# Two waits of one instruction in the other order, and a tile's matmuls dealt out over ten slots instead of nine

**Profile.** How to read it: one execution, slowest core, us unless ns; L and a number is a source line. 1 busy time by engine, 2 the same in 40 slices (tenths; PEclk the granted TensorE clock), 3 DMA queues, 4 the chain that set the end, 5 groups by cost and what they waited for, 6 DMA issues and landing times.

```text
span 752.2 us, 41925 instructions; the slowest of 8 cores (747.4 to 752.2 us)
## 1 busy us (share of the span) xinstructions
PE 608.8 (81%) x15947; PEld 526.6 (70%) x15947; DVE 588.6 (78%) x3793; ACT 294.4 (39%) x1638; POOL 365.9 (49%) x1557
## 2 busy tenths in 40 slices
PE   5766895578989889888888889999998888988733
PEld 1333474467888788787787888888888877887621
DVE  3887675888888888887787788877777888887645
ACT  2333512334645335534343344443334433433221
POOL 2344257555555555555555555545545555552030
PEclk9655755555555555555555555555555555555555
DMA  7920000000000000000000000000000000000000
GB/s 184 303 76 2 1 1 1 3 3 5 5 4 5 4 4 5 4 5 4 4 5 5 4 4 4 5 3 5 4 5 5 4 5 4 4 3 12 2 1 7
DMA packets 5038, 13.48 MB, mean 18 GB/s; under 512 B 1116, under 2 KB 2468, under 8 KB 4708
## 3 DMA queue, kind: packets, MB, share of 16 engines
q1 hardware_dynamic: 4836, 10.80, 5.0%
HBM read 10.53 MB, written 0.26 MB: 14 GB/s over the span
## 4 chain that ended last, share of the span: by engine, by line
DVE 37%; PE 30%; issue 9%; ACT 5%; POOL 1%; DVEq 1%; POOLq 0%
PE s_ps L1291 12%; PE s_ps L1310 7%; DVE r_rec L1509 7%; DVE r_rec L1501 5%; DVE r_rec L1493 5%; DVE r_th_mid L1487 4%; ACT r_th L1186 4%; PE s_ps L1380 2%; DVE r_rec L1520 2%; DVE c_e L1554 2%; DVE r_rec L1513 2%; PE s_ps L1930 2%; PE s_ps L1281 1%; PE s_ps L1419 1%; DVE c_n_in L1544 1%
## 5 line engine op out<-in xcount | busy, mean ns | idle before, releaser
L1291 PE MATMUL s_ps<-r_th,w_c_mid 128*128 128x2 bf16 x2048 | 178.1, 171 | 64.0 <-ACT r_th L1186 62.2
L1186 ACT ACTIVATE r_th<-r_rec 128x4 f32<-128x4 f32 x512 | 105.9, 207 | 267.9 <-DVE r_rec L1509 259.4
L1291 PEld LDWEIGHTS s_ps<-r_th,w_c_mid 128*128 128x128 bf16 x2048 | 136.7, 105 | 92.8 <-ACT r_th L1186 88.7
L1291 PE MATMUL s_ps<-r_th,w_c_hi 128*128 128x2 bf16 x2048 | 166.9, 165 | 0.0
L1129 POOL TENSOR_TENSOR r_scaled<-r_coef,r_rec 128x8 f32<-128x8 f32 x512 | 104.0, 203 | 108.9 <-DVE r_rec L1501 96.9
L1310 PE MATMUL s_ps<-hidden,w_hh_hi 128*128 128x2 bf16 x1536 | 145.6, 165 | 3.0 <-DVE hidden L1526 2.9
L1142 POOL TENSOR_TENSOR r_rec<-r_scaled,r_rec 128x8 f32<-128x8 f32 x512 | 108.4, 212 | 75.9 <-DVE r_rec L1509 27.0
L1310 PE MATMUL s_ps<-hidden,w_hh_mid 128*128 128x2 bf16 x1536 | 145.3, 165 | 0.0
L1291 PEld LDWEIGHTS s_ps<-r_th,w_c_hi 128*128 128x128 bf16 x2048 | 142.4, 108 | 0.2
L1310 PE MATMUL s_ps<-c_h_mid,w_hh_hi 128*128 128x2 bf16 x1536 | 134.6, 165 | 0.0
L1291 PE MATMUL s_ps<-r_th_mid,w_c_hi 128*128 128x2 bf16 x2048 | 126.8, 166 | 1.4 <-DVE r_th_mid L1487 0.8
(11 more groups left out here) (336 smaller groups left out, 1575.3 us busy)
## 6 DMA issues: line engine op xcount, KB each, us to landing
l_w<-in_w_gate_up SPq DMA_DIRECT2D x1, 1408.0 KB, 20.2
g_w_f<-in_gate_w SPq DMA_DIRECT2D x1, 768.0 KB, 8.6
g_w_f<-in_up_w SPq DMA_DIRECT2D x1, 768.0 KB, 10.2
g_w_f<-in_down_w SPq DMA_DIRECT2D x1, 768.0 KB, 12.2
g_ih<-in_w_ih SPq DMA_DIRECT2D x1, 768.0 KB, 13.2
c_w<-in_w_hh SPq DMA_DIRECT2D x1, 768.0 KB, 15.3
l_qkv<-in_w_qkv SPq DMA_DIRECT2D x1, 768.0 KB, 22.1
l_w<-in_w_down SPq DMA_DIRECT2D x1, 704.0 KB, 21.6
```

Of the source, the lines that this page charges most:

```text
L1186: nc.scalar.activation(th[:], q, ACT.Tanh).then_inc(tanh_ready, 1)
L1291: return nc.tensor.matmul(out[:, n * B:(n + 1) * B], w[:, m, n * P:(n + 1) * P], x[:, m], start=False, stop=True, skip_group_check=True)
```

**Timings so far.**

| what | before |
|---|---|
| time, median of 3 runs | 750.79 us (750.31 to 751.37) |
| span of the profiled execution, slowest core | 752.2 us |
| spans of the eight cores | 747.4 to 752.2 us |
| PE busy | 608.8 us (81%) |
| DVE busy | 588.6 us (78%) |
| POOL busy | 365.9 us (49%) |
| ACT busy | 294.4 us (39%) |
| chain that ended last, by engine | DVE 37%, PE 30%, issue 9%, ACT 5% |

**Reference program.**

```python
def _derivative(q, p, drive, coupling, bias):
    i_couple = jnp.tanh(q) @ coupling.T
    dq = q - q ** 3 / 3.0 - p + drive + i_couple + bias
    dp = EPSILON * (q + ALPHA - BETA * p)
...
dq1, dp1 = _derivative(q, p, drive, coupling, bias)
dq2, dp2 = _derivative(q + 0.5 * DT * dq1, p + 0.5 * DT * dp1, drive, coupling, bias)
dq3, dp3 = _derivative(q + 0.5 * DT * dq2, p + 0.5 * DT * dp2, drive, coupling, bias)
dq4, dp4 = _derivative(q + DT * dq3, p + DT * dp3, drive, coupling, bias)
q_next = q + DT / 6.0 * (dq1 + 2 * dq2 + 2 * dq3 + dq4)
...
gate = jax.nn.silu(_quantized_matmul(x, gate_w, gate_scale))
up = _quantized_matmul(x, up_w, up_scale)
return _quantized_matmul(gate * up, down_w, down_scale)
...
gi = x @ W_ih + b_ih
gh = h @ W_hh + b_hh
...
h_new = (1.0 - z) * n + z * h
```

**Patch.** In functions of the scan that have two or three waits ahead of an instruction, the order of the waits is turned. The matmuls of a tile are dealt out as 9, 9, 9, 21, 9, 15, 6, 6, 9, 21 instead of 12, 12, 12, 12, 12, 12, 6, 12, 24. The inputs' biases start at slot 8 instead of 9; the input products that read only the high part of x come first, and those that read its rest last. The gate's scaling moves from slot 2 to 3, its tanh from 3 to 4, and the list of busy slots that the last layers keep out of is written out.

```diff
--- before.py
+++ after.py
@@ -750,7 +750,7 @@
 TILES = S // TILE
 DRIVE_STEPS, FILL_STEPS = 32, 4
 
-TILE_SLOTS = {at: 0 for at in range(4 * TILE_LAG)} | {0: 12, 1: 12, 2: 12, 3: 12, 6: 12, 7: 12, 9: 6, 10: 12, 11: 24}
+TILE_SLOTS = {at: 0 for at in range(4 * TILE_LAG)} | {0: 9, 1: 9, 2: 9, 3: 21, 6: 9, 7: 15, 8: 6, 9: 6, 10: 9, 11: 21}
 
 
 SCAN_COLUMNS = {"osc_bias": 2, "start": 2 * B, "gate_s": FF0 // P, "up_s": FF0 // P, "down_s": 2, "b_ih": 6, "b_hh": 6}
@@ -841,7 +841,7 @@
 
     gaps = {("pe", "dve"): 2, ("pool", "dve"): 2, ("dve", "pe"): 0, ("act", "pe"): 0}
 
-    busy = {at for at, matmuls in TILE_SLOTS.items() if matmuls > (12 if at % 4 == 3 else 0)}
+    busy = {0, 1, 2, 3, 11}
 
 
     tight, tight_for_wide = (0,), (0, 2)
@@ -1127,18 +1127,17 @@
                 if t or i:
                     pool.wait_ge(terms_ready, 4 * t + i)
                 TT(scaled[:], coef[:, i], h_i, ALU.mult).then_inc(scaled_ready, 1)
-                pool.wait_ge(scaled_ready, 4 * t + i + 1)
-
                 if i == 0:
                     if t > 0:
                         pool.wait_ge(clipped, t)
                     q_pair = rec[:, row(t), q_at(0), :].unsqueeze(1).broadcast_to([P, 2, W])
                 else:
-                    pool.wait_ge(state_ready, 4 * t + i)
                     if i == 3:
                         pool.wait_ge(third_ready, t + 1)
+                    pool.wait_ge(state_ready, 4 * t + i)
                     first = THIRD if i == 3 else q_at(0)
                     q_pair = rec[:, row(t), first:q_at(i) + 1:q_at(i) - first, :]
+                pool.wait_ge(scaled_ready, 4 * t + i + 1)
                 TT(rec[:, row(t), base_at(i):base_at(i) + 2, :], scaled[:], q_pair, ALU.add).then_inc(terms_ready, 1)
                 if i == 1:
                     if t > 0:
@@ -1258,7 +1257,7 @@
                                          scale=0.5).then_inc(t_z_ready, 1)
 
             def gated(tile, at):
-                if at == 3:
+                if at == 4:
                     act.wait_ge(gate_ready, tile + 1)
                     nc.scalar.activation(gth[:].rearrange("p c n -> p (c n)"), gate[:].rearrange("p c n -> p (c n)"),
                                          ACT.Tanh).then_inc(th_ready, 1)
@@ -1274,9 +1273,9 @@
 
                 steps = slice(group * FILL_STEPS, (group + 1) * FILL_STEPS)
                 at = group * FILL_STEPS % DRIVE_STEPS * 4 * W
-                pe.wait_ge(drive_ready, 4 * (group * FILL_STEPS // DRIVE_STEPS) + 4)
                 if group > 0:
                     pe.wait_ge(state_ready, 4 * FILL_STEPS * group)
+                pe.wait_ge(drive_ready, 4 * (group * FILL_STEPS // DRIVE_STEPS) + 4)
                 for n, d in enumerate((drive_hi, drive_mid, drive_lo)):
                     nc.tensor.matmul(ps[:, FIELD_BANK, at:at + 4 * W * FILL_STEPS], ident[:],
                                      d[:, steps, :].unsqueeze(2).broadcast_to([P, FILL_STEPS, 4, W]),
@@ -1410,21 +1409,25 @@
                                          b_parts[:, part, at:at + 4].unsqueeze(2).broadcast_to([P, 4, N]),
                                          start=part == 0, stop=True, skip_group_check=True)
                         yield
-                pe.wait_ge(x_mid_ready, tile + 1)
-                for c in range(6):
-                    out = gates_of(RZ_BANK, tile)[:, c] if c < 4 else gates_of(N_BANK, tile)[:, c - 2]
-                    for k in range(2):
-                        hi = x_rows(x_hi, tile)[:, k]
-                        for w, x in ((ih_hi, hi), (ih_hi, x_mid[:, k]), (ih_mid, hi)):
-                            nc.tensor.matmul(out.rearrange("p s b -> p (s b)"), w[:, k, c * P:(c + 1) * P], x,
-                                             start=False, stop=True, skip_group_check=True)
-                            yield
+                for rest in range(2):
+                    if rest:
+                        pe.wait_ge(x_mid_ready, tile + 1)
+                    else:
+                        pe.wait_ge(x_ready, tile + 1)
+                    for c in range(6):
+                        out = gates_of(RZ_BANK, tile)[:, c] if c < 4 else gates_of(N_BANK, tile)[:, c - 2]
+                        for k in range(2):
+                            hi = x_rows(x_hi, tile)[:, k]
+                            for w, x in (((ih_hi, x_mid[:, k]),) if rest else ((ih_hi, hi), (ih_mid, hi))):
+                                nc.tensor.matmul(out.rearrange("p s b -> p (s b)"), w[:, k, c * P:(c + 1) * P], x,
+                                                 start=False, stop=True, skip_group_check=True)
+                                yield
 
             pending = {}
 
             def gated(tile, at):
 
-                started = {0: gate_up, 6: down, 9: inputs}
+                started = {0: gate_up, 6: down, 8: inputs}
                 if at in started:
                     pending[tile] = started[at](tile)
                 matmuls = TILE_SLOTS[at]
@@ -1504,8 +1507,8 @@
 
             def state(t, i):
 
+                dve.wait_ge(field_ready, 4 * t + i + 1)
                 dve.wait_ge(sum_ready, 4 * t + i + 1)
-                dve.wait_ge(field_ready, 4 * t + i + 1)
                 STT(out=rec[:, row(t), q_at(i + 1), :], in0=field(t, i), scalar=A[i], in1=rec[:, row(t), sum_at(i), :], op0=M,
                     op1=AD).then_inc(state_ready, 1)
                 if i == 3:
@@ -1515,8 +1518,8 @@
 
             def third(t):
 
+                dve.wait_ge(state_ready, 4 * t + 2)
                 dve.wait_ge(run_third_ready, t + 1)
-                dve.wait_ge(state_ready, 4 * t + 2)
                 STT(out=rec[:, row(t), THIRD:THIRD + 2, :], in0=rec[:, row(t), q_at(2):q_at(2) + 2, :], scalar=2.0 / 3,
                     in1=run_third[:], op0=M, op1=AD).then_inc(third_ready, 1)
 
@@ -1549,8 +1552,8 @@
                 TT(diff[:], hidden[:, :, t, :], n_out[:], ALU.subtract).then_inc(diff_ready, 1)
 
             def update(t):
+                dve.wait_ge(t_z_ready, t + 1)
                 dve.wait_ge(diff_ready, t + 1)
-                dve.wait_ge(t_z_ready, t + 1)
                 STT(out=e[:], in0=t_z[:], scalar=1.0, in1=diff[:], op0=AD, op1=M).then_inc(e_ready, 1)
 
             def per_feature(scales, width):
@@ -1646,7 +1649,7 @@
 
 
             FUSED_AT = 6
-            GATED = {2: gate_scaled, 4: up_scaled, 5: gated_silu, 8: down_scaled, 9: new_x, 10: x_rest}
+            GATED = {3: gate_scaled, 4: up_scaled, 5: gated_silu, 8: down_scaled, 9: new_x, 10: x_rest}
 
             def before(t, i):
```

**After the run.** Change in run time: +0.92%.

The change makes the kernel slower: 758.36 us (median, 757.93 to 758.65) against 751.08 us for the kernel before, so 7.3 us between the medians. The ratio on record is 1.0092 with a 95% interval of 1.0078 to 1.0106, which makes 6.9 us.

A forecast was written before the change was run, and what follows sets the result against it. The prediction placed the change in the scan's loop of tanh, matmuls, sum and state, 512 slots at 1.05 us, about 535 us of the span. Sum: 750.8 - 9.5 (waits) - 4 (matmuls) = 737 us, range 724 to 748.

The forecast's parts named there:

- of two waits ahead of an instruction the one written first rides on it: Whole program: the other wait gets a semaphore instruction of its own in front, about 0.06 us more.
- the gain of the second to fourth stages: State update in three scan stages of four: 0.045 us gained each, 128 x 3 x 0.045 = 17 us.
- the state's own detour: First stage's state update on VectorE: its sum, last there, takes the detour and costs 0.06 x 128 = 8 us.
- GpSimd's reordered waits: On GpSimd in the scan: said to lie off the loop mostly, with no time given to them.
- the 9.5 us that the order of waits was to gain: State updates in the scan: 17 us gained less 8 us lost, net 9 to 10 us less.
- the new dealing-out of the matmuls: TensorE's fullest slots lose three matmuls; of 13.7 us of state waiting a third comes back, 4 us.
- the last layers' new places: Last layers' work beside the scan: its new placements counted as nothing.
- The rival in the prediction: VectorE's sum last in most slots: some 300 pay 0.06 us, 200 gain 0.045, ending at 760 us; slower given 0.13.

**Why the prediction was wrong.**

The forecast was 737 us, 13.5 us less than before; the kernel took 7.3 us more. The main cause: in the first of the four stages of each time step, the state update on VectorE waits for a chain that runs from the last step's sum on VectorE through three GpSimd instructions (a clip, a scaled product, the terms) to the next sum, and the new order of waits lengthens that chain at two links. That stage grew from 1.047 to 1.24 us (medians), 128 times, which is more than the other three stages gained. With the old order put back in that stage alone, the changed kernel took 745.75 us where the kernel before took 753.66 us, 1% faster than before instead of 0.9% slower. Beside that 753.66 us the whole change, by its ratio, stands at 760.6 us; what is said below of runs against the change is from there.

- Right: that of two waits ahead of an instruction the one written first rides on it and the other passes a semaphore instruction of its own, at a price of about 0.06 us. In the traces the semaphore instruction ahead of the state update waits for TensorE's field before the change and for the sum after it. The same link from sum to state took 0.04 us with the wait riding on the instruction and 0.10 us without. The Trainium skill, Perfetto Trace Analysis, section Identifying Dependency Chains, says that an instruction that waits on several engines may get such semaphore instructions ahead of it; the trace agrees.
- Right: the gain of the second to fourth stages. Forecast 0.045 us each, 17 us in all; the median stage gained 0.047 us (1.047 to 1.00 us), and with the order of waits changed alone these stages took 15.4 us less over the scan. The prediction did not write out where 0.045 us came from. The traces show it: the state followed its sum's end by 0.15 us before and by 0.10 us after, which is the time of the detour that the sum now takes.
- Wrong, and this is the step that failed: the prediction counted for the first stage only the state's own detour, 0.06 us or 8 us in all, and said that GpSimd's reordered waits lie off the loop mostly. In the first stage they lie on it. That stage grew by 0.19 us, three times as much; with the order of waits changed alone the first stages took 20.7 us more over the scan. The profile of before had shown the state following its sum by 0.04 us there, so the sum was last; what was not asked is what the sum itself was waiting for. It followed GpSimd's terms by 0.10 us, and these followed the scaled product by 0.09 us, so what was added to that chain lengthened the stage. With GpSimd's wait alone put back in the first stage the kernel took 752.09 us, 8.5 us less than the change: that is the term put at nothing. With the state's put back too it took 745.75 us, another 6.3 us less, near the 8 us forecast for it.
- Also missed: 0.05 us of the 0.19 is the fourth stage's gain given back. Its state update comes earlier against its sum (0.10 instead of 0.15 us), but the next first stage hangs on that sum, not on that state, so it only waits longer. With both waits put back, the stage takes 1.08 us and not 1.047. By an estimate from the medians this is 128 x 0.05 = 6 us; with the 8.5 us it makes up nearly all of the distance between the 9.5 us that the order of waits was to gain and the 5.2 us that it cost when changed alone.
- Wrong in sign, but small: the new dealing-out of the matmuls was to give 4 us back by taking three matmuls from the fullest slots. Alone it cost 2.2 us (755.89 against 753.66 us). The state's waiting for TensorE went up from 13.7 to 17.4 us, and almost all of the loss lies in the part of the scan beside which the last layers run; where the scan runs alone nothing was won. The prediction counted the last layers' new places as nothing. That the list of busy slots brings the loss is only argued. The prediction also misread the table: slot 9 keeps its 6 matmuls, and slot 3 goes from 12 to 21, as many as are left in slot 11, the fullest before.
- The rival in the prediction was that the sum comes last in most slots beside the last layers' work and some 300 slots pay 0.06 us, 760 us in all. The time came out near it, but by another way. After the change the median state update of every stage does follow its sum by just the 0.10 us of the detour, so the sum is last there; in three stages of four that is still earlier than the 0.15 us of before, and only the first stage loses, where the sum itself also comes later.

The parts roughly add up: 5.2 us for the order of waits alone and 2.2 us for the dealing-out alone make 7.4 us, against 7.3 us for both by the medians and 6.9 us by the ratio.

**What to carry to other kernels.**

Where an instruction has several waits, let the one whose operand is ready last ride on the instruction. Which one it is can differ between the turns of a loop, so it is decided for each turn, and here putting back the order in one turn of four turned +0.9% into -1.0%. Before such a reordering, follow the other operand too, back to where its chain begins: here two chains tied within 0.05 us, and speeding up one while slowing down the other cost all that the second lost. A wait in which an engine spends little time is not off the path for that reason: the sum's waiting for GpSimd was 1.9 us in all in the profile of before, and each link of that chain of short instructions still paid its own detour.

**What the runs showed of the hardware that was not expected.**

A semaphore instruction of its own ahead of an instruction costs about the same on both engines: on VectorE 0.03 to 0.04 us from sum to state without it and 0.10 us with it, on GpSimd 0.08 to 0.09 us from scaled product to terms without it and 0.14 us with it. That holds between two instructions of one engine, where nothing has to come from another one. The Trainium skill, Perfetto Trace Analysis, section DVE / Act Engine Instruction, describes an instruction of VectorE or ScalarE that is decoded first and then waits in a queue for its semaphores; that fits a wait riding on the instruction being the cheap one, though no run here looks inside that queue.
